# Graph attention on one core: jobs of the period put at other tiles of the order

## The chip, the core and the metric

One core of one Trainium2 chip runs the kernel. The metric is device time in microseconds (us) of one launch, from the chip's own records.

## What is computed

For each of 16 graphs (batches) of 512 nodes with 256 features: eight-head attention, masked by the adjacency matrix, then an output projection of the rectified result, a residual sum and a layer norm without weights.

```python
q, k, v = heads(x @ Wq), heads(x @ Wk), heads(x @ Wv)          # 8 heads of 32
scores = einsum('bhnd,bhmd->bhnm', q, k) / sqrt_dk
scores = where(adj, scores, -inf)
out = einsum('bhnm,bhmd->bhnd', softmax(scores), v)
x = layernorm(x + relu(out) @ Wo)
```

## The kernel before

The work runs in periods, one per batch. A period has 32 positions (8 heads by 4 row tiles of 128); heads come in two groups g of four. At every position each engine does its standing part and then the extra jobs that a table written by hand puts behind that position. A table line is (position, job, part, ..., rel): rel says whose batch it is, counted from the batch b of the period. Only this order decides when an instruction is issued; semaphores hold it until its inputs are there. Each engine works strictly in order.

Standing parts, at position n:

- **TensorE (PE)**: `scores_transposed` (L416; for the tile eight positions ahead; two tiles of eight also take the mask by a matmul, L420), then `scores` (L399) of the next batch. Scores have two PSUM banks, so L399 at position n waits until the maximum of position n-2 is done.
- **ScalarE (ACT)**: `probs` (L558), the exponential of the transposed tile, then `seed` (L568), which copies the mask into a PSUM bank two positions ahead of its L416.
- **VectorE (DVE)**: `maximum` (L653), masked row maximum of the score tile.
- **GpSimd (POOL)**: at positions 31, 3, 7 and 15, 19, 23 it adds four probability tiles to the running denominators (L762), three times for each group.

Extra jobs that the change touches:

- `den` (L445, PE) sums the denominators over partitions; `turn`, `invert`, `spread` (L682, L687, L694, DVE) make the reciprocals `inv_t`; `attn` (L773, POOL) multiplies them into `attn_t`, which `evac` (L603, ACT) has copied out of the PV bank. `out` (L507, PE; position 4 on) needs the attn of both groups.
- `pv` (L432, PE): probabilities times V, eight blocks a period.
- `x_t` (L455, PE) transposes x of a later batch; ACT copies it to `x_hi` (L574), DVE makes `x_lo` (L661). Two PSUM banks, `ps_short`, are shared in turn by all such jobs: `den` of group 1, the first `x_t` and the first half of `out` use the same one, in this order. So `x_t` waits for `turn`, and `out` for `x_lo`.
- `mask` (L676, DVE), four pieces a period, makes the mask of the batch after next from `adj_in`.
- `out` on DVE adds the residual (L700); `stats`, `mean`, `shift` (L705 to L718, DVE) with `rstd` (L768, POOL) make the norm; `rows` (L608, ACT) apply it.
- On SyncE (SP) every DMA is issued in the order of `SYNC_JOBS`: `pack` lays Q and K out for the scores (six DMAs of 256 KB, L334), `max` moves three rows of negated maxima (L341), `x` and `adj` load, `store` and `residual` serve the output rows. The first L416 of a group needs `max`: position 24 for group 0 of the next batch.

Of the kernel before, what the change touches and what calls it, by code (L numbers as in the profile page):

```python
# [79 lines left out]
def timed(table, b):  # L80


    def held_back(line):
        return table is not EXTRA and line[1] == "qk" and line[2] >= 2 and line[-1] == 2

    if b.off == -2:
        return [line for line in table if not held_back(line)]
    if b.off == -1:
        early = [(-1,) + line[1:] for line in table if (line[1], line[-1]) in EARLY]
        back = [(2 * line[2] - 4,) + line[1:-1] + (1,) for line in table if held_back(line)]  # L90
        return sorted(early + back + [line for line in table if (line[1], line[-1]) not in EARLY],
                      key=lambda line: line[0])
    return table
# [15 lines left out]
def run_periods(eng, period):  # L109

    for b in range(FIRST, LAST + 1):
# [3 lines left out]

EARLY = (("x_t", 2), ("mask_t", 1), ("v", 1))

SYNC_JOBS = [("x", 1, 2), ("max", 1, 0), ("pack", 1, 1), ("adj", 1, 2), ("pack", 0, 2), ("max", 0, 1), ("x", 0, 3),
             ("store", 0, -1), ("residual", 0, 0), ("adj", 0, 3)]


EXTRA = [(0, "pv", 0, 0, 0), (0, "den", 1, 0, -1), (1, "pv", 0, 1, 0), (1, "max_t", 1, 0, 0), (1, "x_t", 0, 0, 2),
         (3, "mask_t", 0, 0, 1), (4, "out", 0, 0, -1), (7, "out", 0, 1, -1), (8, "out", 1, 0, -1),
# [5 lines left out]

SHORT = [(job, part, rel) for _, job, part, piece, rel in EXTRA if job != "pv" and piece == 0]  # L130

SCALAR_EXTRA = [(1, "max_t", 1, 0), (2, "x_t", 0, 2), (4, "mask_t", 0, 1), (4, "mask_t", 1, 1), (9, "x_t", 1, 2),
                (11, "evac", 0, 0), (12, "qk", 0, 2), (14, "qk", 1, 2), (16, "mask_t", 2, 1), (16, "mask_t", 3, 1),
                (17, "max_t", 0, 1), (19, "rows", 0, -1), (20, "v", 0, 1), (20, "rows", 1, -1), (23, "rows", 2, -1),
                (24, "v", 1, 1), (28, "rows", 3, -1), (28, "qk", 2, 2), (30, "evac", 1, 0), (31, "qk", 3, 2)]

GPSIMD_EXTRA = [(10, "rstd", 0, -1), (15, "attn", 0, 0), (30, "attn", 1, 0)]

VECTOR_EXTRA = [(1, "turn", 1, -1), (1, "invert", 1, -1), (1, "spread", 1, -1), (2, "x_t", 0, 2), (6, "mask", 0, 2),
                (8, "out", 0, -1), (8, "mask", 1, 2), (8, "stats", 0, -1), (9, "x_t", 1, 2), (9, "out", 1, -1),  # L140
                (13, "qk", 0, 2), (14, "stats", 1, -1), (14, "mean", 0, -1), (15, "qk", 1, 2), (16, "shift", 0, -1),
                (17, "turn", 0, 0), (17, "invert", 0, 0), (19, "spread", 0, 0), (25, "mask", 2, 2),
                (27, "mask", 3, 2), (29, "qk", 2, 2), (31, "qk", 3, 2)]


def graph_attention(nc, x, adj, wq, wk, wv, wo, out):
    with ExitStack() as ctx:
# [132 lines left out]
        def among_first(b):  # L280
            return b.off < 2
# [9 lines left out]
        def bank_number(job, part):  # L291
            return [(j, p) for j, p, _ in SHORT].index((job, part)) % 2
# [10 lines left out]
        def wait_short_bank(eng, b, job, part, rel):  # L303
# [4 lines left out]
            while period.off > FIRST:  # L308
                in_bank = [(j, p, r) for _, j, p, piece, r in timed(EXTRA, period)
                           if (j, p, r) in SHORT and piece == 0 and bank_number(j, p) == bank  # L310
# [14 lines left out]
        def _(sp):  # L325
# [18 lines left out]
            def load_x(b, half):  # L344
                if half == 0 or not among_first(b):
                    wait_apart(sp, x_t_ready, b.count(2, half), sp_passed)
                sp.dma_start(x_in_of(b, half), x_v[b.index, :, 2 * half:2 * half + 2, :]).then_inc(x_loaded[half], 16)
# [16 lines left out]
            def period(b):  # L364
                if b.off == FIRST + 1:
                    load_x(Batch(1), 0)
                    load_x(Batch(1), 1)
                for job, part, rel in SYNC_JOBS:
                    if b.plus(rel).exists and not (job == "x" and among_first(b.plus(rel))):
# [9 lines left out]
        def _(pe):  # L379
# [135 lines left out]
            def period(b):  # L515
                for pos in range(-1, TILES):
# [3 lines left out]
                    if b.plus(1).exists and pos >= 0:  # L520
                        scores(b.plus(1), pos)
                    for after, job, part, piece, rel in timed(EXTRA, b):
                        batch = b.plus(rel)
# [110 lines left out]
        def _(dve):  # L634
# [90 lines left out]
            def period(b):  # L725
                if b.off == -1:
                    split_weights(2)
                for pos in range(-1, TILES):
                    if b.plus(1).exists and pos >= 0:
                        maximum(b.plus(1), pos)  # L730
                    for after, job, part, rel in timed(VECTOR_EXTRA, b):
                        if after == pos and b.plus(rel).exists:
# [6 lines left out]
        def _(pool):  # L739
# [37 lines left out]
            def period(b):  # L777
                for pos in range(-1, TILES):
                    batch, n = tile_at(b, pos + LEAD)
                    g, t, i = place(n)  # L780
                    if batch.exists and i == HG - 1 and t > 0 and pos >= 0 and not sums_alone(batch, g):
                        sum_probs(batch, g, t)
                    for after, job, part, rel in timed(GPSIMD_EXTRA, b):
                        if after == pos and b.plus(rel).exists:
# [22 lines left out]
```

## Time and profile before

| | us |
|---|---|
| three runs | 782.07, 776.47, 775.11; median 776.47 |
| the profiled execution | 780.02 |
| its span, first to last instruction | 778.2 |
| mean granted TensorE clock | 0.967 of full speed |

The span is one execution; the 1.8 us outside it are start and end of the launch. A busy share says how long an engine had an instruction running, not that it did nothing but useful work: matmuls are pipelined and overlap in the records. Position n is told by the n-th L399 of a batch.

### The profile page before, as it was taken

The page shows a single profiled execution, that of the slowest core. Times are in us where ns is not written, and L with a number is a line of the kernel's source. Part 1 is how long each engine was busy: PE and PEld are TensorE (multiplying, and loading weights), DVE is VectorE, ACT ScalarE, POOL GpSimd, SP SyncE. Part 2 cuts the span into 40 slices and gives each one's busy share as a digit, 9 for nine tenths or more (in the row PEclk, how much of TensorE's full clock was granted, in tenths as well). Part 3 has the DMA queues.
Part 4 walks back from the last instruction along what each step waited for, and adds up shares of the span by engine and source line. Part 5 has one row for each costly group of instructions (what it writes and reads, how often), then busy time and mean ns, then how long its engine had stood idle before and what let it go on. Part 6 is the DMA issues. An engine that isn't in the chain of part 4 may idle for free.

```text
span 778.2 us, 13110 instructions
## 1 busy us (share of the span) xinstructions
PE 727.9 (94%) x3963; PEld 431.5 (55%) x4024; DVE 579.3 (74%) x1477; ACT 630.2 (81%) x1220; POOL 537.1 (69%) x430
## 2 busy tenths in 40 slices
PE   6789999999999999999999999999999999999883
PEld 5554656555655556566555555665565656655422
DVE  3577688787878788787878878787877878777402
ACT  3248888989897998989798898989899898989861
POOL 4007768696886868698786869688686858869631
PEclk9779999999999999999999999999999999999976
DMA  6745545363547446263646436254744625340101
GB/s 203 175 108 136 123 122 125 120 154 94 141 91 202 96 147 153 82 157 87 176 96 173 128 110 158 85 152 96 185 114 136 156 89 146 87 109 1 55 27 54
DMA packets 63301, 94.37 MB, mean 121 GB/s; under 512 B 4768, under 2 KB 30368, under 8 KB 63232
## 3 DMA queue, kind: packets, MB, share of 16 engines
q1 hardware_dynamic: 62144, 92.49, 45.8%
q10 hardware_dynamic: 1088, 1.05, 0.4%
q8 instruction: 33, 0.54, 0.3%
q14 instruction: 36, 0.29, 0.1%
HBM read 34.60 MB, written 8.39 MB: 55 GB/s over the span
## 4 chain that ended last, share of the span: by engine, by line
PE 74%; DVE 10%; issue 7%; ACT 6%; DMA 1%; SPq 0%; POOL 0%; POOLq 0%; DVEq 0%; ACTq 0%
PE ps_st L416 15%; PE ps_pv L432 14%; PE ps_s L399 14%; PE ps_short L466 8%; PE ps_short L507 7%; PE ps_short L479 6%; DVE ps_s L653 4%; PE ps_short L445 4%; PE ps_short L455 2%; ACT ps_st L568 2%; PE ps_st L420 2%; ACT probs_t L558 2%; DVE x_lo L661 1%; DVE mask L676 1%; PE ps_short L487 1%
## 5 line engine op out<-in xcount | busy, mean ns | idle before, releaser
L653 DVE CUSTOM_DVE_ANT_0 ps_s<-ps_s,mask 128x512 f32<-128x512 f32 x512 | 350.9, 700 | 123.1 <-PE ps_s L399 120.5
L558 ACT ACTIVATE probs_t<-ps_st 128x512 f32<-128x512 f32 x512 | 304.7, 606 | 79.0 <-PE ps_st L416 73.3
L762 POOL TENSOR_TENSOR probs_sum<-probs_sum,probs_t 128x512 f32<-128x512 f32 x248 | 318.8, 1316 | 7.8 <-ACT probs_t L558 1.2
L399 PE MATMUL ps_s<-k_pack,q_pack 96*128 96x512 f32 x512 | 230.7, 452 | 12.7 <-DVE row_max L653 12.7
L416 PE MATMUL ps_st<-q_pack,k_pack 97*128 97x512 f32 x512 | 230.0, 452 | 10.2 <-ACT ps_st L568 8.5
L568 ACT CAST ps_st<-mask_t 128x512 f32<-128x512 bf16 x384 | 230.9, 601 | 2.1
L762 POOL TENSOR_TENSOR probs_sum<-probs_t 128x512 f32<-128x512 f32 x124 | 154.6, 1277 | 54.6 <-ACT probs_t L558 54.6
L416 PEld LDWEIGHTS ps_st<-q_pack,k_pack 97*128 97x128 f32 x512 | 97.4, 191 | 106.5 <-issue 62.0
L773 POOL TENSOR_TENSOR attn_t<-attn_t,inv_t 128x512 f32<-128x512 f32 x32 | 40.9, 1278 | 141.1 <-DVE inv_t L694 133.8
L432 PE MATMUL ps_pv<-probs_t,v_sb 128*32 128x512 f32 x1024 | 131.7, 609 | 0.0
L399 PEld LDWEIGHTS ps_s<-k_pack,q_pack 96*128 96x128 f32 x512 | 100.3, 196 | 33.0 <-DVE row_max L653 20.5
L507 PE MATMUL ps_short<-w_o,attn_t 128*128 128x256 f32 x256 | 67.0, 397 | 10.3 <-DVE x_lo L661 6.7
L653 DVE DVE_READ_ACCUMULATOR2_ANT row_max<- 128x1 f32 x512 | 71.5, 140 | 0.0
L676 DVE TENSOR_SCALAR mask<-adj_in 128x512 bf16<-128x512 int32 x64 | 62.6, 981 | 0.0
L507 PEld LDWEIGHTS ps_short<-w_o,attn_t 128*128 128x128 f32 x256 | 49.2, 197 | 24.2 <-DVE x_lo L661 12.2
L608 ACT ACTIVATE y<-y,shift,rstd 128x256 f32<-128x256 f32 x64 | 38.5, 607 | 16.3 <-DVE shift L718 16.3
L432 PEld LDWEIGHTS ps_pv<-probs_t,v_sb 128*32 128x32 f32 x1024 | 23.9, 110 | 49.2 <-issue 32.1
L768 POOL TENSOR_TENSOR rstd<-var_eps,minus_half 128x4 f32<-128x4 f32 x16 | 16.3, 1020 | 30.8 <-DVE var_eps L714 30.7
L479 PE MATMUL ps_short<-w_hi_v,x_hi 128*128 128x256 f32 x128 | 36.2, 283 | 1.0 <-DVE x_lo L661 1.0
L479 PE MATMUL ps_short<-w_hi_v,x_lo 128*128 128x256 f32 x128 | 36.1, 282 | 0.0
L479 PE MATMUL ps_short<-w_lo_v,x_hi 128*128 128x256 f32 x128 | 36.1, 282 | 0.0
L597 ACT COPY mask_t<-ps_short 128x512 bf16<-128x512 bf16 x64 | 35.1, 617 | 0.0
(100 smaller groups left out, 805.6 us busy)
## 6 DMA issues: line engine op xcount, KB each, us to landing
adj_in<-in_adj SPq DMA_DIRECT2D x32, 512.0 KB, 3.7
q_pack<-hi_q SPq DMA_DIRECT2D x64, 256.0 KB, 3.9
k_pack<-hi_k SPq DMA_DIRECT2D x64, 256.0 KB, 4.8
q_pack<-lo_q SPq DMA_DIRECT2D x32, 256.0 KB, 3.7
k_pack<-lo_k SPq DMA_DIRECT2D x32, 256.0 KB, 5.8
y<-in_x SPq DMA_DIRECT2D x16, 512.0 KB, 4.3
out<-y SPq DMA_DIRECT2D x16, 512.0 KB, 2.9
x_in<-in_x SPq DMA_DIRECT2D x30, 256.0 KB, 3.1
```

Of the source, the lines that this page charges most:

```text
L399: pe.matmul(ps_s[n % 2][:, :], q_pack[b.parity][0:ROWS, g * HG + i, t * P:(t + 1) * P], k_pack[b.parity][0:ROWS, g * HG + i, :], start=Tru ...
L416: mm = pe.matmul(bank[:, :], k_pack[b.parity][0:ROWS + 1, g * HG + i, t * P:(t + 1) * P], q_pack[b.parity][0:ROWS + 1, g * HG + i, :], sta ...
L432: mm = pe.matmul(ps_pv[i * DK:(i + 1) * DK, :], v_sb[b.parity][:, t, h * DK:(h + 1) * DK], probs_t[:, slot_of(g, t), i, :], start=(t == 0) ...
L466: mm = pe.matmul(bank[:, :], w[n][:, k, cols], xt[b.parity][:, k, :], start=(k == 0 and i == 0), stop=(k == KT - 1 and i == 2))
L479: mm = pe.matmul(bank[:, i * D:(i + 1) * D], xt[b.parity][:, k, at], w["v"][:, k, :], start=(k == 0 and p == 0), stop=(k == KT - 1 and p = ...
L507: mm = pe.matmul(bank[:, i * D:(i + 1) * D], attn_t[g][:, t * P:(t + 1) * P], w_o[:, g, :], start=(g == 0), stop=(g == G - 1))
L558: act.activation(probs_t[:, slot_of(g, t), i, :], ps_st[n % ST_BANKS][:, :], ACT.Exp, scale=SCALE).then_inc(probs_ready, 1)
L568: act.copy(ps_st[n % ST_BANKS][:, :], mask_t[b.parity][:, place(n)[1], :]).then_inc(mask_seeded, 1)
L653: dve.tensor_tensor_reduce(ps_s[n % 2][:, :], ps_s[n % 2][:, :], mask[b.parity][:, t, :], 1.0, -3.0e38, ALU.add, ALU.max, row_max[b.parity ...
L676: dve.tensor_scalar(mask[b.parity][:, t, :], adj_in[:, t % 2, :], 0, MASKED, ALU.is_equal, ALU.mult).then_inc(mask_made, 1)
L762: ins = pool.tensor_tensor(probs_sum[g][:, i, :], so_far[:, i, :], probs_t[:, slot_of(g, t), i, :], ALU.add)
L773: pool.tensor_tensor(attn_t[g][:, :], attn_t[g][:, :], inv_t[:, :], ALU.mult).then_inc(attn_ready, 1)
```

## The change

Only the tables change; every job, its operands and its semaphores stay. Some entries of one table move within one position or past no other job of that engine.

```diff
--- before.py
+++ after.py
@@ -115,13 +115,13 @@
 
 EARLY = (("x_t", 2), ("mask_t", 1), ("v", 1))
 
-SYNC_JOBS = [("x", 1, 2), ("max", 1, 0), ("pack", 1, 1), ("adj", 1, 2), ("pack", 0, 2), ("max", 0, 1), ("x", 0, 3),
+SYNC_JOBS = [("x", 1, 2), ("max", 1, 0), ("pack", 1, 1), ("adj", 1, 2), ("max", 0, 1), ("pack", 0, 2), ("x", 0, 3),
              ("store", 0, -1), ("residual", 0, 0), ("adj", 0, 3)]
 
 
-EXTRA = [(0, "pv", 0, 0, 0), (0, "den", 1, 0, -1), (1, "pv", 0, 1, 0), (1, "max_t", 1, 0, 0), (1, "x_t", 0, 0, 2),
+EXTRA = [(0, "den", 1, 0, -1), (1, "pv", 0, 0, 0), (1, "max_t", 1, 0, 0), (1, "x_t", 0, 0, 2), (2, "pv", 0, 1, 0),
          (3, "mask_t", 0, 0, 1), (4, "out", 0, 0, -1), (7, "out", 0, 1, -1), (8, "out", 1, 0, -1),
-         (8, "out", 1, 1, -1), (9, "x_t", 1, 0, 2), (9, "pv", 0, 2, 0), (9, "pv", 0, 3, 0), (11, "qk", 0, 0, 2),
+         (8, "out", 1, 1, -1), (9, "x_t", 1, 0, 2), (10, "pv", 0, 2, 0), (10, "pv", 0, 3, 0), (11, "qk", 0, 0, 2),
          (12, "qk", 0, 1, 2), (13, "qk", 1, 0, 2), (14, "qk", 1, 1, 2), (15, "mask_t", 1, 0, 1), (16, "pv", 1, 0, 0),
          (17, "den", 0, 0, 0), (17, "max_t", 0, 0, 1), (17, "pv", 1, 1, 0), (19, "v", 0, 0, 1), (20, "v", 0, 1, 1),
          (22, "v", 1, 0, 1), (23, "v", 1, 1, 1), (24, "pv", 1, 2, 0), (24, "pv", 1, 3, 0), (26, "qk", 2, 0, 2),
@@ -131,16 +131,16 @@
 
 SCALAR_EXTRA = [(1, "max_t", 1, 0), (2, "x_t", 0, 2), (4, "mask_t", 0, 1), (4, "mask_t", 1, 1), (9, "x_t", 1, 2),
                 (11, "evac", 0, 0), (12, "qk", 0, 2), (14, "qk", 1, 2), (16, "mask_t", 2, 1), (16, "mask_t", 3, 1),
-                (17, "max_t", 0, 1), (19, "rows", 0, -1), (20, "v", 0, 1), (20, "rows", 1, -1), (23, "rows", 2, -1),
-                (24, "v", 1, 1), (28, "rows", 3, -1), (28, "qk", 2, 2), (30, "evac", 1, 0), (31, "qk", 3, 2)]
-
-GPSIMD_EXTRA = [(10, "rstd", 0, -1), (15, "attn", 0, 0), (30, "attn", 1, 0)]
-
-VECTOR_EXTRA = [(1, "turn", 1, -1), (1, "invert", 1, -1), (1, "spread", 1, -1), (2, "x_t", 0, 2), (6, "mask", 0, 2),
-                (8, "out", 0, -1), (8, "mask", 1, 2), (8, "stats", 0, -1), (9, "x_t", 1, 2), (9, "out", 1, -1),
-                (13, "qk", 0, 2), (14, "stats", 1, -1), (14, "mean", 0, -1), (15, "qk", 1, 2), (16, "shift", 0, -1),
-                (17, "turn", 0, 0), (17, "invert", 0, 0), (19, "spread", 0, 0), (25, "mask", 2, 2),
-                (27, "mask", 3, 2), (29, "qk", 2, 2), (31, "qk", 3, 2)]
+                (17, "max_t", 0, 1), (19, "rows", 0, -1), (20, "v", 0, 1), (23, "rows", 1, -1), (23, "rows", 2, -1),
+                (24, "v", 1, 1), (28, "rows", 3, -1), (28, "qk", 2, 2), (31, "qk", 3, 2), (31, "evac", 1, 0)]
+
+GPSIMD_EXTRA = [(0, "attn", 1, -1), (13, "rstd", 0, -1), (15, "attn", 0, 0)]
+
+VECTOR_EXTRA = [(0, "turn", 1, -1), (1, "invert", 1, -1), (1, "spread", 1, -1), (2, "x_t", 0, 2), (7, "mask", 0, 2),
+                (8, "out", 0, -1), (8, "stats", 0, -1), (9, "out", 1, -1), (9, "x_t", 1, 2), (10, "stats", 1, -1),
+                (12, "mask", 1, 2), (13, "qk", 0, 2), (14, "mean", 0, -1), (15, "qk", 1, 2), (15, "shift", 0, -1),
+                (17, "turn", 0, 0), (17, "invert", 0, 0), (19, "spread", 0, 0), (23, "mask", 2, 2),
+                (28, "mask", 3, 2), (30, "qk", 2, 2), (31, "qk", 3, 2)]
 
 
 def graph_attention(nc, x, adj, wq, wk, wv, wo, out):
```

In words: on PE `den` of group 1 comes ahead of the PV blocks at position 0, the first two PV blocks stand at positions 1 and 2, and the third and fourth at 10. On DVE `turn` of group 1 comes a position earlier, mask pieces 0, 1 and 3 come later (7, 12, 28) and piece 2 earlier (23), the second statistics come at 10, `shift` at 15, `qk` 2 (the low part of Q of group 1) at 30. On POOL `attn` of group 1 stands at position 0 of the next period, so behind the additions of position 31 instead of ahead of them. On ACT `evac` of group 1 follows the copy `qk` 3, and `rows` 1 stands at 23. On SP `max` of group 0 is issued ahead of `pack` of group 0.

## Rows read from the trace of the kernel before

**Rows 1.** Page, part 1 (busy us, share, instructions) and part 6 (us to landing).

```profile
PE 727.9 (94%) x3963; PEld 431.5 (55%) x4024; DVE 579.3 (74%) x1477; ACT 630.2 (81%) x1220; POOL 537.1 (69%) x430
...
k_pack<-lo_k SPq DMA_DIRECT2D x32, 256.0 KB, 5.8
```

**Rows 2.** Timeline, PE: start us, us, instruction; starts of three periods (position 0).

```profile
101.41 0.45 PE L399 MATMUL ps_s<-k_pack,q_pack 96*128 96x512 f32 x1
...
324.34 0.44 PE L399 MATMUL ps_s<-k_pack,q_pack 96*128 96x512 f32 x1
...
681.05 0.44 PE L399 MATMUL ps_s<-k_pack,q_pack 96*128 96x512 f32 x1
```

**Rows 3.** Waits from 101.4 to 681: us in total, times, longest.

```profile
PE ps_s L399 <- DVE row_max L653: 6.8, 13, 0.5
PE ps_short L507 <- DVE x_lo L661: 6.7, 13, 0.5
...
PEld ps_short L455 <- DVE den_t L682: 4.4, 13, 0.3
```

**Rows 4.** Timeline, PE: positions 1 to 4, then 7, then 16 and 17.

```profile
326.90 0.40 PE L399 MATMUL ps_s<-k_pack,q_pack 96*128 96x512 f32 x1
...
329.60 0.40 PE L399 MATMUL ps_s<-k_pack,q_pack 96*128 96x512 f32 x1
...
330.08 0.40 PE L399 MATMUL ps_s<-k_pack,q_pack 96*128 96x512 f32 x1
...
331.28 0.39 PE L399 MATMUL ps_s<-k_pack,q_pack 96*128 96x512 f32 x1
332.18 1.13 PE L507 MATMUL ps_short<-w_o,attn_t 128*128 128x256 f32 x4 [0.51 <-DVE x_lo L661]
...
334.78 0.50 PE L399 MATMUL ps_s<-k_pack,q_pack 96*128 96x512 f32 x1
335.11 1.03 PE L507 MATMUL ps_short<-w_o,attn_t 128*128 128x256 f32 x4
...
348.00 0.40 PE L399 MATMUL ps_s<-k_pack,q_pack 96*128 96x512 f32 x1
...
349.67 0.40 PE L399 MATMUL ps_s<-k_pack,q_pack 96*128 96x512 f32 x1
```

**Rows 5.** Timeline, DVE and ACT: positions 1 and 2.

```profile
327.49 0.70 DVE L653 CUSTOM_DVE_ANT_0 ps_s<-ps_s,mask 128x512 f32<-128x512 f32 x1 [0.44 <-PE ps_s L399]
...
328.11 0.71 DVE L682 STREAM_TRANSPOSE den_t<-ps_short 128x512 f32<-128x512 f32 x1
...
331.44 0.69 DVE L661 TENSOR_TENSOR x_lo<-ps_short,x_hi 128x512 fp32r<-128x512 f32 x1 [0.48 <-ACT x_hi L574]
...
330.81 0.59 ACT L574 CAST x_hi<-ps_short 128x512 fp32r<-128x512 f32 x1
```

**Rows 6.** Timeline, ACT and POOL: position 31, then the wait of POOL.

```profile
324.06 0.60 ACT L558 ACTIVATE probs_t<-ps_st 128x512 f32<-128x512 f32 x1
...
330.08 1.28 POOL L773 TENSOR_TENSOR attn_t<-attn_t,inv_t 128x512 f32<-128x512 f32 x1 [7.30 <-DVE inv_t L694]
331.31 4.97 POOL L762 TENSOR_TENSOR probs_sum<-probs_t 128x512 f32<-128x512 f32 x4
```

**Rows 7.** Timeline, PE, DVE and POOL: positions 27 to 30.

```profile
364.64 0.39 PE L399 MATMUL ps_s<-k_pack,q_pack 96*128 96x512 f32 x1
...
366.96 0.50 PE L399 MATMUL ps_s<-k_pack,q_pack 96*128 96x512 f32 x1 [0.52 <-DVE row_max L653]
...
364.74 1.50 DVE L676 TENSOR_SCALAR mask<-adj_in 128x512 bf16<-128x512 int32 x1
...
364.67 1.28 POOL L762 TENSOR_TENSOR probs_sum<-probs_sum,probs_t 128x512 f32<-128x512 f32 x1
...
365.92 1.45 POOL L762 TENSOR_TENSOR probs_sum<-probs_sum,probs_t 128x512 f32<-128x512 f32 x1
```

**Rows 8.** Timeline, PE: position 24 of the period before 59.5.

```profile
49.64 0.80 PE L416 MATMUL ps_st<-q_pack,k_pack 97*128 97x512 f32 x1 [1.42 <-DMA q_pack<-q_pack]
```

## Prediction

> **What bounds the kernel now.** I read the page first, then the PE timeline by period, the waits of the steady stretch, and for each wait on PE the timelines of the engines that end it. The page has PE busy for 94% of the span, ACT for 81%, DVE for 74% and POOL for 69% [rows 1]. So PE sets the pace, and a change of order can win only what PE still waits, or lose by making it wait. The PE timeline is strictly periodic: from 101.41 to 681.05 lie 13 full periods [rows 2], 44.59 us each. The waits of that stretch then show what recurs. Two rows have a PE matmul waiting exactly 13 times: `out` for `x_lo`, 6.7 us in all, and a score matmul for a row maximum, 6.8 us [rows 3]. That is 0.51 and 0.52 us a period, and there is no third of that size. A weight load of `x_t` waits 0.34 us a period for `turn` [rows 3], partly under running matmuls. POOL's longest wait, 7.30 us for `inv_t` [rows 6], delays additions that nobody waits for; by itself it costs nothing. The steady part therefore has some 1.1 to 1.4 us a period to give, no more.
>
> **The wait of `out` at position 4.** L399 of position 4 starts at 331.28 and `out` at 332.18, 0.90 later; at position 7, with nothing to wait for, it is 0.33 (334.78 to 335.11), and that group of four is 0.10 shorter, 1.03 against 1.13 [rows 4]. The wait costs 0.57 + 0.10 = 0.67 us. Its chain is `den`, `turn`, `x_t`, `x_hi`, `x_lo`, `out`, all through one bank. `turn` stands behind the maximum of 327.49, before which DVE had idled 0.44 us for PE, and starts at 328.11 [rows 5]. Moved ahead of that maximum it can start at 327.05, 1.06 earlier. `den` alone at position 0 lets PE reach position 1 after 1.67 us (as a lone block takes at position 16, 348.00 to 349.67 [rows 4]), at 326.01, which is 0.89 before 326.90. So `x_t` comes about 0.85 earlier, and `x_hi` (330.81) and `x_lo` (331.44) [rows 5] with it, for ACT there follows PE. `out` followed the start of `x_lo` by 0.74 us; from 330.6 that makes 331.34.
>
> What is late next is `attn` of group 1, which PE needs as well. It now runs at 330.08, as soon as `inv_t` is there, and the additions come after [rows 6]. Behind the change the additions go first: they need the exponential that ends at 324.66, take 4.97, and `attn` takes 1.28 [rows 6], so it is done at 330.9. PE asks for it at 331.28 + 0.33, plus 0.06 for the split below: 331.67. Both inputs are there, with 0.3 and 0.7 us to spare. I take the whole 0.67; the bounds are 0 and 0.67.
>
> **The split of the PV blocks.** Positions 0 to 2 now take 5.74 us (324.34 to 330.08), with 2.70 at position 1 and 0.48 at position 2 [rows 2, 4]. After: `den` alone 1.67, position 1 with a PV block in the same place, 2.70 less about 0.2 of the wait for `turn`, and a lone PV block 1.67: together 5.84, so +0.10, or +0.30 if that wait was all hidden. I take 0.06, since `den` and PV cost slightly different amounts, and keep 0 to 0.30. PV blocks 3 and 4 leave the `x_t` of position 9 for position 10: one more change of shape on PE, +0.05, at most the 0.2 by which a lone block (1.67 - 0.48 = 1.19) exceeds half of two.
>
> **The wait at position 30.** The score matmul of position 30 starts at 366.96 after 0.52 us of waiting for the maximum of position 28, which stands behind mask piece 3, 364.74 and 1.50 long [rows 7]. Behind the change that maximum goes first: L399 of position 28 starts at 364.64 [rows 7], a maximum starts 0.59 after its matmul (326.90 to 327.49 [rows 4, 5]) and the next instruction 0.62 later (327.49 to 328.11), so the mask is tried at 365.85. How long it lasts depends on POOL. At 364.74 an addition had been running since 364.67; it ended at 365.95 and the mask at 366.24, 0.29 later [rows 7]. Tried at 365.85, the mask again gets in behind that addition and ends about 366.24, so the maximum of position 29 is done well before PE wants position 31 (about 1.2 us after position 30). The gain is 0.52. But the next addition starts at 365.92 [rows 7], only 0.07 later. If it gets in first, the mask ends 1.25 later, the wait goes to position 31, and hardly anything of the 0.52 is left. Bounds 0 to 0.52; I take 0.52, because the two engines are paced by the same chain here (`spread`, `attn`, additions) and `rows` 1, moved off position 20, makes PE if anything earlier.
>
> The Trainium skill (SBUF — State Buffer, Who interferes with whom) says that VectorE in a two-port mode and GpSimd share one port pair by an exclusive lock, and that whichever issues first holds it for the whole instruction while the other blocks. The 1.50 us of this mask against the 1.28 us addition agree [rows 7]. By that rule the 0.07 us decide the whole 0.52; this is the second rival below.
>
> **The maxima transfer.** In the period before 59.5 PE waits 1.42 us once at position 24 for `max`, which stands behind six `pack` DMAs on SP [rows 8]. Issued ahead of them it moves three rows with nothing in front. I take 1.4, once; bounds 0 and 1.42. `pack` goes out some 2 positions later instead; it is wanted at position 0 of the next period, 15 positions or 20.9 us on (44.59 / 32 each [rows 2]), and one of its DMAs lands in 5.8 us [rows 1]. `x`, queued behind, is wanted later still.
>
> **At nothing.** `rstd` passes no other POOL job. Mask pieces 0 to 2 have the whole next period before their first reader; `adj`, which waits for piece 1, then goes out 4 positions later and has 11 (15 us) until piece 2. If a mask delays DVE, the residual sum and the bank of the second `x_t` are late next, by at most the 1.25 of one addition. `stats` and `shift` feed `rows`, 4 positions on. `qk` 2 has its bank needed by `den` a little after position 0; it is out just before. `evac` moves past one copy, 0.6 us, and `attn` has 5 us. The tail is the same chain in the same order.
>
> **The sum.** A period: -0.67 + 0.06 + 0.05 - 0.52 = -1.08; 13 of them -14.0. The shorter period ahead (59.5 to 101.4) has the mask wait too, -0.5, and `max` gives -1.4: -15.9. The profiled execution took 780.02 (span 778.2 and 1.8 around it), so 764.1 by its own measure; it lies 3.55 above the median of 776.47, and from that the sum gives 760.6.
>
> **Rivals.**
>
> - *All of it holds* (0.52): 760.6; own range 754 to 766.
> - *The mask comes second* (0.20): at 365.92 the addition gets in first, 0.52 x 13 + 0.5 = 7.3 come back: 767.9. For it speaks the margin of 0.07; against it that `rows` leaves PE earlier.
> - *ACT caps the gain* (0.08): with 81% busy it feeds every L416 by a seed two positions ahead; if the seeds of positions 28 to 30 are no earlier, PE waits for them in place of the maximum. The same 7 us: 768.
> - *`attn` is late by less than the gain* (0.12): `spread` now runs while POOL adds, which no row shows (POOL always waited for it). If it is held up for one addition, 1.25, PE waits up to 0.6 at position 4: 13 x 0.6 = 8, so 768 to 769. The same skill section says that an instruction with one SBUF input outside those modes does not contend; no run here shows it for `spread`.
> - *Slower* (0.05): `attn` stands behind four additions. If these start 2.7 us late, at 327.4 (POOL still busy with the last group), `attn` ends at 333.6 and PE waits 1.9 a period at position 4; net +0.8, 13 x 0.8 - 1.9 = +8.5: 785. It decides from a delay of 1.75 us (0.7 to spare plus 1.08 won). Against it: POOL is idle 7.30 us there now [rows 6].
> - *No effect* (0.03): DVE or POOL shift so that each wait only moves: 776.
>
> **How the numbers follow.** A measurement here tells about 1%, so 768.7 is the bound. Faster by over 1%: the first case, most of the second and third, half of the fourth: 0.79. Within 1%: 0.15. Slower: 0.06. The range 753 to 771 holds the first four cases with their unknowns.
>
> **What would show it.** After: a period of 43.5 from L399 to L399; no wait of L507 for `x_lo` and none for `attn`; no wait of L399 for the row maximum; the additions of position 31 ahead of `attn`; no DMA wait at position 24. Wrong would be a PE wait on `attn_t`, a mask of position 28 that ends near 367.5, or L416 waiting for ACT at positions 29 to 0.

## The result and the profile after

The changed kernel takes 751.5 us in the median (747.87 to 753.94), the kernel before 778.17 beside it: ratio 0.9645, 95% interval 0.9599 to 0.9691. That is faster, as forecast, and 1.5 us below the lower end of the range. The profiled execution took 753.94 us with a span of 752.1; against the profiled one of before the span is 26.1 us shorter, where the sum said 15.9.

PE is the bound more than before, and ACT and POOL follow closer behind [rows 1]. Page of after, part 1:

```profile
PE 719.3 (96%) x4024; PEld 427.5 (57%) x4024; DVE 566.0 (75%) x1477; ACT 630.5 (84%) x1220; POOL 534.5 (71%) x430
```

The stretches, each cut at an L399 (first score, position 0 of the first period, of the first full period, of batch 15): length, busy time of each engine, granted clock as a share of 2.4 GHz, DMA share and GB/s. Of before, then of after:

```profile
24.70:59.50 34.80, 28.24 (x71) 16.63 (x72) 26.19 (x72) 11.66 (x22) 0.00 (x0) 0.71 0.55 129
59.50:101.40 41.90, 39.54 (x221) 22.82 (x225) 31.04 (x77) 37.16 (x73) 31.98 (x25) 1.00 0.51 124
101.40:681.05 579.65, 565.36 (x3174) 339.88 (x3225) 469.25 (x1196) 508.45 (x989) 442.87 (x351) 1.00 0.49 129
681.05:778.20 97.15, 77.32 (x390) 37.20 (x393) 44.52 (x118) 63.97 (x124) 54.08 (x44) 0.86 0.18 50
```

```profile
25.40:57.40 32.00, 27.27 (x74) 15.79 (x72) 26.21 (x71) 11.56 (x22) 0.00 (x0) 0.73 0.56 132
57.40:98.10 40.70, 39.35 (x225) 22.65 (x224) 29.84 (x78) 36.86 (x72) 31.86 (x25) 1.00 0.53 128
98.10:656.90 558.80, 558.80 (x3225) 336.44 (x3224) 457.02 (x1197) 508.74 (x989) 440.44 (x351) 1.00 0.53 134
656.90:752.10 95.20, 76.29 (x394) 37.66 (x392) 44.54 (x118) 64.28 (x125) 54.06 (x44) 0.88 0.18 52
```

The 13 full periods give 579.65 - 558.80 = 20.8 us, 1.60 each. PE was idle for 14.3 us of the stretch before (579.65 - 565.36) and for none of it after. That is 1.10 a period; the other 0.50 (565.36 - 558.80 = 6.6 us in all) was time in which PE counted as busy. The period ahead gives 1.2, the stretch up to it 2.8 (its start came 0.7 later), the tail 2.0.

Where a period became shorter is read from the starts of L399 in the PE timeline; medians over the full periods:

| positions | before | after | change | forecast |
|---|---|---|---|---|
| 0 to 2 (`den`, PV, `x_t`) | 5.74 | 5.76 | +0.02 | +0.06 |
| 3 | 1.21 | 0.99 | -0.22 | 0 |
| 4 (`out`) | 2.10 | 1.34 | -0.76 | -0.67 |
| 9 and 10 (`x_t`, PV) | 3.44 | 3.43 | -0.01 | +0.05 |
| 11 | 1.20 | 1.17 | -0.03 | 0 |
| 23 and 26 (`rows` 1) | 2.79 | 2.68 | -0.11 | 0 |
| 29 to 31 (mask 3) | 3.13 | 2.65 | -0.48 | -0.52 |
| whole period | 44.59 | 42.99 | -1.60 | -1.08 |

Every other position is equal within 0.02; the rows add up to -1.59. The waits of the full periods of after (from 101.4 to 660; us in total, times, longest):

```profile
POOL rstd L768 <- DVE var_eps L714: 70.4, 13, 5.7
...
PEld ps_st L416 <- ACT ps_st L568: 32.3, 56, 0.8
...
POOL attn_t L773 <- DVE inv_t L694: 26.9, 13, 2.1
```

Neither L507 for `x_lo` nor L399 for the row maximum is in that list any more [rows 3]. What has grown is the wait of the weight load of L416 for the seed on ACT, which leaves no idle time on PE; before it was this:

```profile
PEld ps_st L416 <- ACT ps_st L568: 8.6, 40, 0.8
```

Positions 0 to 4 in the timeline of after; the period starts at 313.07:

```profile
313.07 0.40 PE L399 MATMUL ps_s<-k_pack,q_pack 96*128 96x512 f32 x1
...
313.44 5.00 POOL L762 TENSOR_TENSOR probs_sum<-probs_t 128x512 f32<-128x512 f32 x4 [1.31 <-ACT probs_t L558]
...
315.55 0.71 DVE L682 STREAM_TRANSPOSE den_t<-ps_short 128x512 f32<-128x512 f32 x1
...
317.13 0.71 DVE L694 STREAM_TRANSPOSE inv_t<-inv_den 128x512 f32<-128x512 f32 x1
...
318.39 1.29 POOL L773 TENSOR_TENSOR attn_t<-attn_t,inv_t 128x512 f32<-128x512 f32 x1
...
319.05 0.69 DVE L661 TENSOR_TENSOR x_lo<-ps_short,x_hi 128x512 fp32r<-128x512 f32 x1 [0.54 <-ACT x_hi L574]
...
319.82 0.40 PE L399 MATMUL ps_s<-k_pack,q_pack 96*128 96x512 f32 x1
319.82 0.86 PEld L507 LDWEIGHTS ps_short<-w_o,attn_t 128*128 128x128 f32 x4
...
320.06 1.03 PE L507 MATMUL ps_short<-w_o,attn_t 128*128 128x256 f32 x4
```

`out` follows L399 of position 4 by 0.24 us, with no wait; before it was 0.90 [rows 4]. `attn` starts where the additions end and is done at 319.68, 0.14 ahead of its first reader (the weight load at 319.82); `x_lo` is done at 319.74, 0.08 ahead of it.

Position 3, a gain that the sum did not have. Before, then after: the seed of position 2 on ACT, the transposes of `mask_t` on PE, and the weight load of the next L416.

```profile
330.30 0.59 ACT L568 CAST ps_st<-mask_t 128x512 f32<-128x512 bf16 x1
...
330.32 0.62 PE L497 MATMUL ps_short<-ident_bf,mask 128*128 128x128 bf16 x8
...
330.94 0.19 PEld L416 LDWEIGHTS ps_st<-q_pack,k_pack 97*128 97x128 f32 x1 [0.17 <-ACT ps_st L568]
330.94 0.50 PE L416 MATMUL ps_st<-q_pack,k_pack 97*128 97x512 f32 x1
```

```profile
317.91 0.59 ACT L568 CAST ps_st<-mask_t 128x512 f32<-128x512 bf16 x1
...
319.06 0.45 PEld L497 LDWEIGHTS ps_short<-ident_bf,mask 128*128 128x128 bf16 x8 [0.28 <-issue]
...
319.47 0.19 PEld L416 LDWEIGHTS ps_st<-q_pack,k_pack 97*128 97x128 f32 x1
319.50 0.48 PE L416 MATMUL ps_st<-q_pack,k_pack 97*128 97x512 f32 x1
```

From the transposes to the load it was 0.62 us (330.32 to 330.94), and is 0.41 (319.06 to 319.47): the 0.2 of this position. The seed now ends 0.56 ahead of the transposes. Before, PE counts as busy through this wait: its row of L497 ends at 330.94, where L416 starts.

Mask piece 3 in after:

```profile
352.38 1.29 POOL L762 TENSOR_TENSOR probs_sum<-probs_sum,probs_t 128x512 f32<-128x512 f32 x1
...
353.44 0.52 DVE L676 TENSOR_SCALAR mask<-adj_in 128x512 bf16<-128x512 int32 x1
...
353.64 1.46 POOL L762 TENSOR_TENSOR probs_sum<-probs_sum,probs_t 128x512 f32<-128x512 f32 x1
```

It is tried 0.20 us ahead of the next addition, waits out the end of the running one (353.67) and takes 0.52 instead of 1.50 [rows 7].

### The profile page after: what moved, and what is told of

Read it like the earlier page. It is cut to its first block, busy times and chain, and to the rows that moved or that the text cites. A ratio compares the mean times of both kernels' runs of the same rounds, so it can differ in the third digit from the quotient of the medians.

```text
span 752.1 us, 13171 instructions
## 1 busy us (share of the span) xinstructions
PE 719.3 (96%) x4024; PEld 427.5 (57%) x4024; DVE 566.0 (75%) x1477; ACT 630.5 (84%) x1220; POOL 534.5 (71%) x430
## 4 chain that ended last, share of the span: by engine, by line
PE 88%; ACT 4%; issue 2%; DVE 2%; POOL 2%; DMA 1%; POOLq 0%; ACTq 0%; DVEq 0%
PE ps_st L416 18%; PE ps_s L399 16%; PE ps_pv L432 15%; PE ps_short L466 11%; PE ps_short L507 7%; PE ps_short L479 6%; PE ps_short L445 4%; PE ps_st L420 4%; PE ps_short L487 2%; PE ps_short L455 2%; PE ps_short L497 2%; ACT probs_t L558 2%; ACT ps_st L568 1%; POOL probs_sum L762 1%; DVE ps_s L653 1%
## 5 line engine op out<-in xcount | busy, mean ns | idle before, releaser
L416 PE MATMUL ps_st<-q_pack,k_pack 97*128 97x512 f32 x512 | 232.7, 457 | 6.3 <-ACT ps_st L568 6.2
L399 PE MATMUL ps_s<-k_pack,q_pack 96*128 96x512 f32 x512 | 231.7, 453 | 4.7 <-DVE row_max L653 4.0
L416 PEld LDWEIGHTS ps_st<-q_pack,k_pack 97*128 97x128 f32 x512 | 97.8, 192 | 109.8 <-ACT ps_st L568 50.8
L399 PEld LDWEIGHTS ps_s<-k_pack,q_pack 96*128 96x128 f32 x512 | 100.7, 197 | 20.9 <-DVE row_max L653 12.3
L507 PE MATMUL ps_short<-w_o,attn_t 128*128 128x256 f32 x256 | 66.8, 397 | 4.7 <-POOL attn_t L773 4.7
L507 PEld LDWEIGHTS ps_short<-w_o,attn_t 128*128 128x128 f32 x256 | 50.8, 200 | 14.7 <-issue 6.3
L420 PE MATMUL ps_st<-mask_t,ident_bf 128*128 128x512 bf16 x128 | 50.9, 397 | 0.0
L608 ACT ACTIVATE y<-y,shift,rstd 128x256 f32<-128x256 f32 x64 | 36.6, 602 | 16.3 <-DVE shift L718 16.3
L676 DVE TENSOR_SCALAR mask<-adj_in 128x512 bf16<-128x512 int32 x64 | 40.1, 628 | 0.2 <-DMA adj_in<-in_adj 0.2
```

Source lines behind the costliest of these rows:

```text
L399: pe.matmul(ps_s[n % 2][:, :], q_pack[b.parity][0:ROWS, g * HG + i, t * P:(t + 1) * P], k_pack[b.parity][0:ROWS, g * HG + i, :], start=Tru ...
L416: mm = pe.matmul(bank[:, :], k_pack[b.parity][0:ROWS + 1, g * HG + i, t * P:(t + 1) * P], q_pack[b.parity][0:ROWS + 1, g * HG + i, :], sta ...
L420: mm = pe.matmul(bank[:, :], ident_bf[:, :], mask_t[b.parity][:, t, :], start=False, stop=True, skip_group_check=True)
L507: mm = pe.matmul(bank[:, i * D:(i + 1) * D], attn_t[g][:, t * P:(t + 1) * P], w_o[:, g, :], start=(g == 0), stop=(g == G - 1))
```

## The experiments

In the diffs only the entries that move are shown. Where no interval is given, the time is that of one profiled execution; what is read from these is the length of the full period, not their total: it is the median from one L399 of position 0 to the next over the 13 full periods. Kernels that should not differ in it agree within 0.02 us (44.57 to 44.59).

### The parts alone, on the kernel before

**`max` ahead of `pack` alone.**

```diff
-("pack", 0, 2), ("max", 0, 1)
+("max", 0, 1), ("pack", 0, 2)
```

> The order of before with one edit: the maxima transfer of group 0 issued ahead of the packs of group 0. The prediction: 1.4 us less, once, before the first full period; the full period stays at 44.59. Rival: the wait taken away also changes the granted clock of the start, so the first full period begins more than 2 us earlier (in the changed kernel it began at 98.1 against 101.4, 3.3 us earlier, with 0.75 us lost in the first 25 us). A second rival: each full period gains too, because packs and maxima share the DMA queues.

774.57 us, the full period unchanged (44.58). PE timeline, position 23 and the first L416:

```profile
46.75 0.79 PE L399 MATMUL ps_s<-k_pack,q_pack 96*128 96x512 f32 x1
47.34 0.63 PE L416 MATMUL ps_st<-q_pack,k_pack 97*128 97x512 f32 x1
```

The DMA wait [rows 8] is gone; from L399 of position 23 to the first L416 it is 0.59 us instead of 2.04, so -1.45. From the first score to the first full period it is 73.84 us against 76.75, twice that. Of the rest, 1.13 lie ahead of position 23, which came 21.81 us after the first score, 22.94 before. That is not the edit's: the run of `rows` 1 below, without it, has 21.80. There PE, earlier at position 23 (47.09), waited longer for the same transfer, 2.91 us to its L416:

```profile
50.01 0.79 PE L416 MATMUL ps_st<-q_pack,k_pack 97*128 97x512 f32 x1 [2.12 <-DMA q_pack<-q_pack]
```

Mask piece 2 alone and `den` with `turn`, also without this edit and with position 23 after 21.8 us, have 2.81 and 2.77. So with PE as early as that the edit is worth 2.2 to 2.3 us (to 0.59), and 1.45 only against the late PE of the profile before.

**The chain alone:** `den` ahead of PV, the PV blocks at 1 and 2, `turn` at 0, `attn` behind the additions.

```diff
-(0, "pv", 0, 0, 0), (0, "den", 1, 0, -1), (1, "pv", 0, 1, 0)
+(0, "den", 1, 0, -1), (1, "pv", 0, 0, 0), (2, "pv", 0, 1, 0)
-(30, "attn", 1, 0)
+(0, "attn", 1, -1)
-(1, "turn", 1, -1)
+(0, "turn", 1, -1)
```

> The order of before with the chain edits alone: denominators ahead of the PV blocks of positions 0 to 2, turn one position earlier, attn of group 1 behind the additions of position 31. The prediction: the wait of the output projection at position 4 goes, 0.67 less and 0.06 more for the split, so a full period of 43.98. Rival (a term left out): with ACT served earlier the seed of position 4 comes earlier too, and position 3 takes 0.99 in place of 1.21, so 43.75 or less.

771.68 us, period 43.66: -0.93, of which position 4 has -0.77, position 3 -0.21 and positions 0 to 2 +0.06. The wait of L507 for `x_lo` is gone from the list; the one for the row maximum is still there:

```profile
PE ps_s L399 <- DVE row_max L653: 4.0, 14, 0.5
```

So the terms of `out` and of the seed come from this chain together, and they are more than the -0.67 of the prediction.

**Mask piece 3 alone.**

```diff
-(27, "mask", 3, 2)
+(28, "mask", 3, 2)
```

> The order of before with one edit: mask piece 3 on DVE behind the maximum of position 28 in place of 27. The prediction: the mask gets in behind the running addition, takes about 0.4 to 0.6 us, the wait of position 30 goes and the period is 44.07. Rival (the mask comes second, margin 0.07 us): the mask takes about 1.5 us again, the wait moves to position 31 and the period is 44.4 to 44.6.

775.24 us, period 44.17: -0.41. The piece takes 0.42 us; it is tried 0.05 ahead of the next addition in the period shown, 0.05 to 0.09 in all 13, where the prediction had 0.07. Position 29 falls from 1.16 to 0.52, and 30 and 31 give back 0.21. The prediction's side of the toss, a little smaller than its 0.52.

```profile
453.63 0.42 DVE L676 TENSOR_SCALAR mask<-adj_in 128x512 bf16<-128x512 int32 x1
...
453.68 1.52 POOL L762 TENSOR_TENSOR probs_sum<-probs_sum,probs_t 128x512 f32<-128x512 f32 x1
```

**`rows` 1 alone.**

```diff
-(20, "rows", 1, -1)
+(23, "rows", 1, -1)
```

> The order of before with one edit: rows 1 on ACT at position 23 in place of 20. The prediction gave this no time. Theory after the result: the seed of position 24 comes earlier, position 23 takes 1.39 in place of 1.59, and the period is 44.39. Rival: ACT does the same work by position 26 and gives the 0.2 back there, so 44.5 to 44.59.

777.54 us, period 44.57, no change. Position 23 has -0.20: the seed that its L416 needs is done 0.65 us after the L399 instead of 1.14, since ACT has one row less to apply ahead of it. Behind position 23 ACT has one more, and the load of L416 behind the L399 of position 26 waits 0.30 for its seed instead of 0.20 (+0.09); the mask wait at position 29 takes the last 0.10. Alone the edit is worth nothing.

**The same entry put back in the changed kernel.**

```diff
-(23, "rows", 1, -1)
+(20, "rows", 1, -1)
```

> The changed order with one part undone: rows 1 on ACT back at position 20. Alone in the order of before, rows 1 at 23 shortened position 23 by 0.20 and the period by 0.02. Theory: its 0.20 counts only where the maxima wait of position 30 is gone, so undoing it here costs 0.1 to 0.2 a period (43.1 to 43.2). Rival: rows 1 is worth 0.02 here too (43.0) and the difference between the sum of the parts (1.36) and the whole (1.59) lies elsewhere.

750.48 us, period 43.10, +0.11: where the mask wait is gone, the 0.1 stays won.

The chain, the mask piece and `rows` 1 so give 0.93 + 0.41 + 0.11 = 1.45 of the 1.60. The last 0.15 lie at positions 0 to 2, 11 and 29 to 31; the other entries of the change were not run alone, and where they come from stays open.

### What the gain at positions 3 and 4 needs

**`den` and `turn` early, but the PV block stays at position 0** (kernel before; `attn` where it was).

```diff
-(0, "pv", 0, 0, 0), (0, "den", 1, 0, -1)
+(0, "den", 1, 0, -1), (0, "pv", 0, 0, 0)
-(1, "turn", 1, -1)
+(0, "turn", 1, -1)
```

> The order of before with two edits: the denominators ahead of the first PV block at position 0, and turn one position earlier; the PV blocks stay at 0 and 1, attn of group 1 stays at 30. Theory: x_t waits no longer for turn, but PE reaches position 1 no earlier, so x_lo comes some 0.2 earlier only: position 4 keeps 0.4 to 0.7 of its 0.76 and position 3 its 1.21; period 44.2 to 44.5. Rival: the two edits carry the gain, positions 0 to 4 take 8.1 in place of 9.05 and the period is 43.7 or less.

774.06 us, period 44.30. Only position 1 gains (2.70 to 2.43: `x_t` no longer waits for `turn`); positions 3 and 4 keep 1.21 and 2.10. The 0.98 there need the PV block gone from position 0, so that PE reaches position 1 and `x_t` 0.9 us earlier: the chain alone, which gains them, differs from this run only by the PV blocks and by `attn`, and `attn` is worth nothing in the changed kernel (below).

**`turn` back at position 1** (changed kernel).

```diff
-(0, "turn", 1, -1)
+(1, "turn", 1, -1)
```

> The changed order with one part undone: turn of group 1 back behind the maximum of position 1. Theory: the x transposition waits for its bank again, the low part of x is late at position 4 and a wait of the output projection of 0.3 to 0.7 us comes back: 43.3 to 43.7. Rival: the denominators ahead of the PV blocks are enough, since PE now reaches position 1 0.9 us earlier and the maximum with it: 43.0 to 43.1.

757.39 us, period 43.53, +0.54, of the size expected but at another place: position 1 takes 2.97 instead of 2.43, and position 4 stays at 1.34. Waits from 101.4 to 660, which hold this position 12 times:

```profile
PEld ps_short L455 <- DVE den_t L682: 7.3, 12, 0.6
...
PE ps_short L455 <- DVE den_t L682: 3.8, 12, 0.3
```

`x_t` waits for `turn`, PE as a whole is late by that, and `x_lo` is no longer late against PE.

**`attn` ahead of the additions again** (changed kernel).

```diff
-(0, "attn", 1, -1)
+(30, "attn", 1, 0)
```

> The changed order with one part undone: attn of group 1 on POOL ahead of the additions of position 31 again. Theory of the prediction: the swap on POOL gives nothing by itself, the earlier turn does; attn then runs as soon as the reciprocals are there, earlier than now, and the period stays at 42.99 within 0.05. Rival: the additions come up to 5 us later, meet the mask pieces and the probability slots, and the period is 0.2 or more longer.

753.06 us, period 42.99. The wait of POOL only changes its name:

```profile
POOL attn_t L773 <- DVE inv_t L694: 100.7, 26, 5.9
...
POOL rstd L768 <- DVE var_eps L714: 8.2, 13, 1.2
```

The exchange of `attn` and the additions is worth nothing.

### What decides mask piece 3

**Piece 2 at position 23** (kernel before, piece 3 stays at 27).

```diff
-(25, "mask", 2, 2)
+(23, "mask", 2, 2)
```

> The order of before with one edit: mask piece 2 at position 23 in place of 25, piece 3 left at 27. Theory (formed after the runs before): piece 2 makes POOL start its next addition behind it, and two maxima later piece 3 comes 0.07 us behind the start of the addition after that, whatever the phase was before; two positions apart the pieces always miss. With piece 2 moved, piece 3 at 27 is short (0.4 to 0.6 us), and the period is 44.1 to 44.2 as with piece 3 moved. Rival: the miss by 0.07 us is chance, piece 3 stays at 1.5 us and the period at 44.5 or more.

774.35 us, period 44.57: nothing. Its additions and the try of piece 3:

```profile
451.97 1.29 POOL L762 TENSOR_TENSOR probs_sum<-probs_sum,probs_t 128x512 f32<-128x512 f32 x1
...
453.21 1.31 POOL L762 TENSOR_TENSOR probs_sum<-probs_sum,probs_t 128x512 f32<-128x512 f32 x1
...
453.25 1.55 DVE L676 TENSOR_SCALAR mask<-adj_in 128x512 bf16<-128x512 int32 x1
```

0.04 us too late, and the piece takes 1.55.

**Piece 2 at 23 and `rows` 1 at 23** (kernel before).

```diff
-(25, "mask", 2, 2)
+(23, "mask", 2, 2)
-(20, "rows", 1, -1)
+(23, "rows", 1, -1)
```

> The order of before with mask piece 2 at 23 and rows 1 at 23, piece 3 left at 27. Theory: with piece 2 away the phase is free, and rows 1 brings PE 0.1 earlier against POOL, so piece 3 is tried just before the next addition in place of 0.04 behind its start: it takes 0.4 to 0.6 us, the wait of position 30 goes, and with position 23 at 1.39 the period is 44.0 to 44.1. Rival: piece 3 stays at 1.5 us, period 44.5.

771.75 us, period 44.07: -0.52, with piece 3 at 0.42 us. Two edits that are each worth nothing alone give half a microsecond: the 0.1 that `rows` 1 brings forward carries the piece past the boundary.

**Piece 3 back at 27** (changed kernel, so piece 2 and `rows` 1 at 23).

```diff
-(28, "mask", 3, 2)
+(27, "mask", 3, 2)
```

> The changed order with one part undone: mask piece 3 back behind the maximum of position 27. Theory: the piece is tried while an addition runs, takes 1.3 to 1.5 us, and a wait for a row maximum of 0.4 to 0.6 us comes back at position 30: 43.4 to 43.6. Rival: with rows 1 away PE is earlier against POOL, the piece is tried late in an addition, is short, and nothing comes back: 43.0.

752.76 us, period 42.97, as the changed kernel. The piece gets in 0.09 us ahead of the next addition:

```profile
436.02 1.29 POOL L762 TENSOR_TENSOR probs_sum<-probs_sum,probs_t 128x512 f32<-128x512 f32 x1
...
437.17 0.42 DVE L676 TENSOR_SCALAR mask<-adj_in 128x512 bf16<-128x512 int32 x1
...
437.26 1.48 POOL L762 TENSOR_TENSOR probs_sum<-probs_sum,probs_t 128x512 f32<-128x512 f32 x1
```

So position 28 as such, which the prediction argued from, is not needed.

**Both pieces back at 25 and 27** (changed kernel).

```diff
-(23, "mask", 2, 2), (28, "mask", 3, 2)
+(25, "mask", 2, 2), (27, "mask", 3, 2)
```

> The changed order with mask pieces 2 and 3 both back, at 25 and 27; moving piece 3 back alone left the period at 42.97. Theory of the two positions: piece 3 takes 1.5 us again, a wait for the row maximum of 0.4 to 0.5 us comes back at position 30, and the period is 43.3 to 43.5. Rival: the moved rows 1 keeps PE out of step with POOL, piece 3 is short, 43.0.

760.75 us, period 43.57, +0.58: position 29 takes 1.26 and piece 3 is slow again, 0.07 us behind the start of an addition, although `rows` 1 stands at 23:

```profile
441.87 0.75 DVE L676 TENSOR_SCALAR mask<-adj_in 128x512 bf16<-128x512 int32 x1
...
443.73 1.29 POOL L762 TENSOR_TENSOR probs_sum<-probs_sum,probs_t 128x512 f32<-128x512 f32 x1
...
443.80 1.51 DVE L676 TENSOR_SCALAR mask<-adj_in 128x512 bf16<-128x512 int32 x1
```

In all six kernels with the pieces at 25 and 27 (before, `max` alone, the chain alone, `rows` 1 alone, `den` with `turn`, this one) piece 3 is tried 0.06 to 0.08 us behind the start of an addition in every full period and takes 1.49 to 1.52. The 0.1 of `rows` 1 does not free it; a greater distance between the pieces does. The traces show what holds the distance. In all 13 periods of the six kernels neither DVE nor POOL is idle between the two pieces. Counted from the end of piece 2, DVE tries piece 3 after 1.18 us, behind two maxima, and the addition starts after 1.10 to 1.12. In the kernel before piece 2 ends at 363.56, the addition starts at 364.67 and piece 3 is tried at 364.74 [rows 7]:

```profile
363.00 0.56 DVE L676 TENSOR_SCALAR mask<-adj_in 128x512 bf16<-128x512 int32 x1
```

With piece 2 at 23 DVE has 2.1 us and more of idle time between the pieces, in which it waits for PE; then PE sets the moment, and the 0.1 of `rows` 1 counts.

### Further orders

**All `rows` earlier** (changed kernel).

```diff
-(19, "rows", 0, -1), (23, "rows", 1, -1), (23, "rows", 2, -1), (28, "rows", 3, -1)
+(17, "rows", 0, -1), (17, "rows", 1, -1), (19, "rows", 2, -1), (23, "rows", 3, -1)
```

> The changed order, with the rows jobs of ACT at 17, 17, 19 and 23 in place of 19, 23, 23 and 28: ACT idles 0.8 us at position 17 and is behind at 23 to 31, where L416 waits for seeds. Theory: positions 26, 30 and 31 lose 0.09, 0.07 and 0.1, so a period of 42.7 to 42.8 and a ratio to before about 0.004 below that of the changed kernel (0.9645). Rival: rows at 17 delay the probabilities of position 18 and L416 at 19 or 20, period 43.0 or more.

750.38 us in the median, ratio 0.9664 to the kernel before (0.9592 to 0.9736), period 42.97. Positions 26 and 31 gain 0.18, position 19 loses 0.16: not to be told from the changed kernel.

**PV blocks joined with other matmuls of their shape** (on the order above, `attn` at 30).

```diff
-(1, "pv", 0, 0, 0), (2, "pv", 0, 1, 0)
+(0, "pv", 0, 0, 0), (1, "pv", 0, 1, 0)
-(16, "pv", 1, 0, 0), (17, "den", 0, 0, 0), (17, "max_t", 0, 0, 1), (17, "pv", 1, 1, 0)
+(17, "den", 0, 0, 0), (17, "pv", 1, 0, 0), (17, "pv", 1, 1, 0), (17, "max_t", 0, 0, 1)
```

> As the run before it, and on PE the first PV block joins the denominators at position 0, the second stands behind the x transposition at position 1, the fifth joins the sixth and the denominators at 17; attn of group 1 on POOL at 30. A PV block in a group costs PE 0.2 to 0.3 us less than alone. Theory: 0.3 less at positions 0 to 2, 0.2 to 0.3 less at 16 and 17, so a period of 42.2 to 42.4 and a ratio of about 0.95. Rival: the output projection at position 4 waits again for the low part of x or for attn, since they had 0.3 us and 0.1 us to spare: 42.6 or more.

786.67 us, ratio 1.012 (1.0065 to 1.0175), period 45.40. Three waits on PE that the order above has not:

```profile
PE ps_st L416 <- ACT ps_st L568: 13.3, 12, 1.1
...
PE ps_pv L432 <- ACT attn_t L603: 6.8, 12, 0.6
PE ps_short L507 <- DVE x_lo L661: 6.7, 13, 0.5
```

PV at position 0 waits for `evac`, which stands behind the copy `qk` 3 on ACT and frees its bank; position 0 takes 3.30, `x_t` is late, and the wait of `out` is back to the tenth [rows 3]. The next largest loss is at position 19, 2.56 instead of 1.36: there L416 waits 1.1 for a seed on ACT. ACT had idled up to 1.3 ahead of it for the transposed maxima, which now stand behind two PV blocks at 17.

**Less joined:** the second PV block at 3, the fifth at 17 (changed kernel).

```diff
-(2, "pv", 0, 1, 0), (16, "pv", 1, 0, 0)
+(3, "pv", 0, 1, 0), (17, "pv", 1, 0, 0)
```

> The changed order with two lone PV blocks joined to other PE work: that of position 2 stands ahead of the mask transposition at position 3, that of position 16 with the one of 17 (behind the denominators and the maxima). Theory: a lone block costs 0.2 more than one in a group, so 0.2 less over positions 2 and 3 and 0.2 to 0.35 less over 16 and 17, a period of 42.4 to 42.6 and a ratio to before about 0.01 below that of the changed kernel (0.9645). Rival: ACT, now without the pauses of PE, is late with its seeds at positions 4 or 19 and the period stays at 42.9 or more.

755.54 us, ratio 0.9708 (0.9671 to 0.9744), period 43.19, +0.21. Positions 2 and 3 win 0.10, positions 16 and 17 lose 0.32. No order that was run has a period shorter than that of the changed kernel by more than the 0.02 within which periods agree.

## Where the prediction was right and where its sum failed

**The step that failed.** The mechanism was right: the waits for `x_lo` and for the row maximum were there to win, and both are gone. What failed is the step from them to a limit: that a change of order "can win only what PE still waits", 1.1 to 1.4 us a period, "no more". PE's idle time was 1.10 a period, the period became 1.60 shorter, and the other 0.50 was time in which PE counted as busy. A weight load that waits under a matmul still shown as running leaves no idle time on PE, and yet what follows comes later (0.2 us at position 3). So the terms for the followers of PE (the seed at position 3, `rows` 1, the tail) stood at nothing, and the term for `out` was bounded at 0.67, where the chain gave 0.98.

**The wait of `out`: right, the floor mis-sized.** The prediction took the 0.33 us of position 7 as the least from L399 to `out`. At position 4 it is 0.24, so 0.66 + 0.10 = 0.76 instead of 0.67, beyond the bound that was given. Its chain came as forecast or earlier: counted from position 0, `turn` at 2.48 us (forecast 2.71), `x_lo` at 5.98 (6.26), `attn` done at 6.61 (6.56). PE asked earlier too (matmul at 6.99, forecast 7.33; its weight load at 6.75), so the spare for `attn` is 0.14, not 0.7, and that for `x_lo` 0.08, not 0.3.

**Left out: the seed of position 2.** ACT was followed only as far as `x_hi`. But its seed for the next L416 was the wait behind it at position 3: -0.22 a period. The [rows 3] of the prediction held the waits with 13 equal entries; this one was hidden in a row of 40. That the chain carries it is shown by the runs of the chain alone (-0.21) and of `den` with `turn` (0).

**Left out: `rows` 1.** "Makes PE if anything earlier" was right and was not costed. It is worth 0.11 a period in the changed kernel, nothing in the one before.

**The splits: mis-sized.** They came to +0.02 and -0.01 instead of +0.06 and +0.05. The lone blocks cost what the prediction's rows said: positions 0 and 2 take 1.67 each, 3.34 instead of 3.04. But position 1 gives 0.27 back (2.70 to 2.43), where about 0.2 was taken. That this is the wait for `turn` is shown by `den` with `turn`, which has the 2.43 with the PV blocks unmoved.

**The mask: right in its size (-0.48 against -0.52) and in its reason, as far as it went.** Whether the piece gets in ahead of an addition decides it, as the prediction and its second rival had it, and alone the edit has the forecast margin (0.05 to 0.09 against 0.07). What it did not see is that the edits move the margin: it was 0.20 us in the changed kernel, and with piece 2 and `rows` 1 moved, piece 3 gets in at its old position too. Piece 2 at 23, costed at nothing, is worth nothing alone but half a microsecond together with `rows` 1.

The Trainium skill (SBUF — State Buffer, Who interferes with whom) has a lock that the first to issue holds for its whole instruction; the runs agree, with 0.42 us for a piece that came 0.09 ahead of an addition and 1.55 for one that came 0.04 behind. The other sentence of the Trainium skill that the prediction cites, that an instruction with one SBUF input outside those modes does not contend, is now shown for `spread`: 0.71 us while POOL adds, as it was with POOL waiting.

**The maxima transfer: right for the PE of the profile before,** -1.45 against -1.4. With PE as early at position 23 as in the changed kernel (21.8 us after the first score) it is worth 2.2 to 2.3, as said above.

**At nothing.** The period ahead of the full ones gave 1.2, not 0.5: alone in that period the mask gives 0.65 and the chain 0.55, and the chain was left out there. In the first stretch position 23 came 1.1 us earlier after the first score; kernels without an edit there vary by as much (21.4 to 22.9), so this is not put down to the change. In the tail the sum had 0 and the profiles differ by 2.0. Up to its position 24 the granted clock is 1.00 in both, and 1.3 of the 2.0 are won there, 0.58 of it at position 3 and 0.36 at positions 11 to 14 (before, then after):

```profile
681.05:713.71 32.66, 31.30 (x182) 17.59 (x183) 25.77 (x69) 27.57 (x54) 25.89 (x21) 1.00 0.29 66
```

```profile
656.94:688.29 31.35, 30.84 (x183) 17.24 (x182) 25.24 (x68) 27.93 (x55) 25.67 (x21) 1.00 0.30 71
```

"The same chain in the same order" so did not make the tail equal. The other 0.7 lie where the granted clock falls at different moments; tails over the runs range from 89.5 (granted clock 0.94) to 99.4 us, so these are not put down to the change.

**The rivals.** `attn` is not late (no L507 waits for it in the full periods). The additions of position 31 start 0.37 us into the period, 0.05 behind the forecast exponential (0.32), not 2.7 late. ACT caps a small part of the gain: position 29 gives 0.66, but positions 30 and 31 take back 0.17. At 31, where 0.09 of it lie, the load of L416 waits for its seed in every full period; the prediction had named this among the signs that it was wrong:

```profile
312.73 0.19 PEld L416 LDWEIGHTS ps_st<-q_pack,k_pack 97*128 97x128 f32 x1 [0.25 <-ACT ps_st L568]
```

With all `rows` earlier this wait is gone and position 31 is back at 0.66.

**The sum.** A period: -0.76 - 0.22 + 0.02 - 0.01 - 0.03 - 0.11 - 0.48 = -1.59, against -1.08. Of the missing 0.51, 0.22 are the seed, 0.11 `rows` 1, 0.10 the splits, 0.09 the floor, and 0.03 position 11; 0.04 go the other way at the mask. Over 13 periods that is 6.8 of the 10.2 us; 2.0 lie in the tail, 0.7 in the period ahead and 0.7 in the first stretch. The range failed on the upper side of the gain: the bounds of most terms ended at the value taken, so nothing in it could be larger than forecast, although the one wait that moves PE also moves the engines that follow PE.

## What to carry to other kernels

When a wait on the bounding engine is taken away, follow every engine that is fed by it for the next few steps: they come earlier too, and waits that were spread over rows with mixed counts fall with it; a range needs room for that side. Do not take the idle time of the bounding engine for the most that can be won: read the waits of its weight loads as well, position by position. An edit that is worth nothing alone can be worth half a microsecond together with another where two engines take turns at something, so cost such a place by the distance to the boundary and by all edits that shift either side. Compare periods by position, not totals, when start and tail vary by more than the effect.

## What the runs showed of the hardware that was not expected

- For a mask piece on DVE beside POOL's additions 0.13 us decide: it took 0.42 us when it was tried 0.09 ahead of an addition, 1.55 when tried 0.04 behind its start. A piece that took longer than 0.42 ended 0.28 to 0.29 us behind the addition that it met (medians of the runs). Both sides pay: the addition that follows piece 2 or 3 takes 1.45 to 1.49 us (medians again) instead of 1.27 to 1.30.
- With the pieces at 25 and 27, the distance of piece 3 behind the start of an addition was 0.06 to 0.08 us in six kernels whose periods differ by up to 1.0 us (43.57 to 44.59): both engines worked without a pause from the end of piece 2 on, DVE for 1.18 us up to piece 3, POOL for 1.10 to 1.12 up to the addition.
- The tail took 89.5 to 99.4 us over the runs; the change of order has 1.3 of that where the clock is the same. The granted clock of that stretch was 0.94 for 89.5 us, 0.88 for 95.2, 0.86 for 97.15 and 0.85 for 99.4: PE has gaps there (in after it is busy for 76.3 of the 95.2 us), and part of it was granted 1.2 instead of 2.4 GHz.
